# Constant rows, first expert's weights, later weights and the token copy in a fused attention and mixture-of-experts kernel

## The edit

- The constant rows of stack 0 are written by two ACT instructions in slot 19 of step -2, and copied to stacks 1 to 3 by DMAs of SP's queue, two each: stack 1 ahead of the restacking of block half 1, stack 2 behind it, stack 3 in step 0. DVE's eight memsets go. DVE takes the moments of block 0 first. The bias product is a fill of slot 20 of step -2. The gate's weights are loaded later and split by POOL at the end of step -1. SP stores the two pads at the end of step 1 instead of the end.
- Expert 0's weights are loaded at the end of step 15, into buffers of x and stack 0 that are free by then, and merged in step 16: PE updates two units each in slots 4, 12 and 21, DVE adds one slot later and subtracts four slots later, ACT rounds in the same slots. The result lies in what was stack 1. The second part starts without expert 0's loads and merges, with constants shared between the parts, and ACT's table for silu is asked for ahead of the first rows.
- Expert 1's weights are loaded as six units; expert e + 2's as one unit in each early tile of expert e.
- `gates` copies the token numbers into a second buffer without waiting; a new `keep_token` waits for the scatter and copies them to the index list, after `keep_meta` and the unit's low half, just ahead of `y_sum`.

The diff, changed lines only, without renamings and waits of no weight:

```diff
@@ -64,6 +64,8 @@
+BIAS_AT = (-2, 20)
+MERGES = {4: (0, 1), 12: (2, 3), 21: (4, 5)}
@@ -228,7 +236,12 @@
-        CONST = 12
+        CONST = 9
+        w_in = [x[p % XR][:].rearrange("p a d -> p (a d)")[:, h * 512:h * 512 + 512]
+                for p in range(NB - XR, NB - XR + 3) for h in range(2)]
+        w0 = tables["w0"][:].rearrange("p s h t -> p (s h t)")[:, 0:2 * UNITS * 512]\
+            .rearrange("p (h n) -> p h n", h=2)
+        lora_first = stack[0][:, 0].rearrange("p h t -> p (h t)")[:, 0:LORA]
         def ready(fill):
@@ -303,11 +318,40 @@
             def stack_max(b):
-                if b < RING:
-                    sp.wait_ge(stack_const, 2 * (b + 1))
+                if b == 0:
+                    sp.wait_ge(stack_const, 2)
+                elif b < RING:
+                    sp.wait_ge(const_copied[b - 1], 32)
+            def clear():
+                sp.wait_ge(const, CONST)
+                sp.dma_start(dram["y"][TOKENS:TOKENS + FT].rearrange("(a p) d -> p a d", p=P),
+                             padding[:, :, 0:D]).then_inc(pad_stored, 16)
+                sp.dma_start(dram["rows"][EXPERTS * REGION:EXPERTS * REGION + FT].rearrange("(a p) d -> p a d", p=P),
+                             padding[:]).then_inc(pad_stored, 16)
+            def copy_const(k):
+                sp.wait_ge(stack_const, 2)
+                for side, end in ((0, ROW_K), (1, COL_K)):
+                    sp.dma_start(stack[k][ROW_K - 1:end, side], stack[0][ROW_K - 1:end, side])\
+                        .then_inc(const_copied[k - 1], 16)
+            def load_first():
+                sp.wait_ge(st_ready, (2 * NB - 3) * HALF_SLOTS)
+                for g in range(4):
+                    sp.dma_start(lora_first[RANK * g:RANK * g + RANK, :], dram["lora_expert"][g, 0])\
+                        .then_inc(first_loaded, 16)
+                for i, p in enumerate(range(NB - XR, NB - XR + 3)):
+                    sp.wait_ge(x1_stored[p % XR], 32 * (p // XR + 1))
+                    sp.wait_ge(ln["r"]["done"], TT * (p + 1))
+                    sp.dma_start(x[p % XR][:].rearrange("p a d -> p (a d)"),
+                                 dram["w_units"][0][:, 2 * i:2 * i + 2].rearrange("p u n -> p (u n)"))\
+                        .then_inc(first_loaded, 16)
             def store(p, n):
@@ -326,15 +370,17 @@
-            sp.dma_start(gate_w[:], dram["wg"]).then_inc(gate_loaded, 16)
+            sp.dma_start(gate_w[:], dram["wg"]).then_inc(gate_loaded, 16)
+                if q == 0:
+                    copy_const(3)
@@ -353,16 +399,17 @@
+                        copy_const(1)
+                        copy_const(2)
-            sp.wait_ge(const, CONST)
-            sp.dma_start(dram["y"][TOKENS:TOKENS + FT].rearrange("(a p) d -> p a d", p=P),
-                         padding[:, :, 0:D]).then_inc(pad_stored, 16)
-            sp.dma_start(dram["rows"][EXPERTS * REGION:EXPERTS * REGION + FT].rearrange("(a p) d -> p a d", p=P),
-                         padding[:]).then_inc(pad_stored, 16)
+                if q == 1:
+                    clear()
+                if q == NB - 1:
+                    load_first()
@@ -396,12 +443,13 @@
-            pool.wait_ge(gate_loaded, 16)
-            pool.tensor_copy(gate_hi[:], gate_w[:]).then_inc(const, 1)
-            pool.wait_ge(const, 10)
-            pool.tensor_tensor(gate_lo[:], gate_w[:], gate_hi[:], ALU.subtract).then_inc(const, 1)
-            pool.tensor_copy(hold_pool[:, 0:1], ones[:, 0:1]).then_inc(const, 1)
+            def split_gate():
+                pool.wait_ge(gate_loaded, 16)
+                pool.tensor_copy(gate_hi[:], gate_w[:]).then_inc(gate_split, 1)
+                pool.wait_ge(gate_split, 1)
+                pool.tensor_tensor(gate_lo[:], gate_w[:], gate_hi[:], ALU.subtract).then_inc(gate_split, 1)
             def split_ctx(p):
@@ -448,11 +496,13 @@
+                if q == -1:
+                    split_gate()
         @block.tensor
         def _(pe):
-            pe.wait_ge(const, CONST)
+            pe.wait_ge(const, 4)
             def weights(n, c, cols):
@@ -618,7 +675,17 @@
-            run(("bias", 0, 0))
+            def update(u):
+                if u == 0:
+                    pe.wait_ge(first_loaded, 16 * 7)
+                if u > 1:
+                    pe.wait_ge(sum_ready, u - 1)
+                for lhs, rhs, out in lora_product(u):
+                    ins = pe.matmul(s_bank[u % 2][:].rearrange("p n t -> p (n t)")[:, out],
+                                    lora_first[0:LORA_K, lhs], lora_first[0:LORA_K, rhs], start=True, stop=True)
+                ins.then_inc(low_ready, 1)
@@ -630,6 +697,9 @@
+                    if q == NB and u in MERGES:
+                        for w in MERGES[u]:
+                            update(w)
         @block.scalar
         def _(act):
@@ -700,6 +770,19 @@
+            def constants():
+                act.wait_ge(const, 1)
+                for side in range(2):
+                    act.mul(stack[0][ROW_K - 1:COL_K, side],
+                            ones[ROW_K - 1:COL_K, 0:1].unsqueeze(2).to_broadcast([COL_K - ROW_K + 1, HEADS, BT]),
+                            float(side)).then_inc(stack_const, 1)
+            def weights_high(u):
+                act.wait_ge(sum_ready, u + 1)
+                act.copy(w0[:, 0, u * 512:u * 512 + 512], w_in[u]).then_inc(w_hi_ready, 1)
@@ -717,6 +800,8 @@
+                    if (q, u) == (-2, 19):
+                        constants()
@@ -728,6 +813,9 @@
+                    if q == NB and u in MERGES:
+                        for w in MERGES[u]:
+                            weights_high(w)
@@ -868,13 +956,25 @@
-            def constants(k):
-                dve.memset(stack[k][ROW_K - 1:COL_K, 0], 0.0).then_inc(stack_const, 1)
-                dve.memset(stack[k][ROW_K - 1:COL_K, 1], 1.0).then_inc(stack_const, 1)
-            for k in range(RING - 1):
-                constants(k)
+            def add(u):
+                dve.wait_ge(first_loaded, 16 * 7)
+                dve.wait_ge(low_ready, u + 1)
+                dve.tensor_tensor(w_in[u], s_bank[u % 2][:].rearrange("p n t -> p (n t)"), w_in[u], ALU.add)\
+                    .then_inc(sum_ready, 1)
+            def weights_low(u):
+                at = slice(u * 512, u * 512 + 512)
+                dve.wait_ge(w_hi_ready, u + 1)
+                dve.tensor_tensor(w0[:, 1, at], w_in[u], w0[:, 0, at], ALU.subtract).then_inc(w_lo_ready, 1)
+            def first_moments(p):
+                dve.wait_ge(x_loaded[p % XR], 16 * (p // XR + 1))
+                moments("a", p, range(TT), True, True)
+            first_moments(0)
+            scales("a", 0)
@@ -882,9 +982,6 @@
-            dve.wait_ge(*ready(("bias", 0, 0)))
-            dve.tensor_tensor(bias_o[:], of(("bias", 0, 0))[:, 0:D], bias_o[:], ALU.add)\
-                .then_inc(free(("bias", 0, 0))[0], 1)
@@ -901,11 +998,17 @@
-                    if u == 1 and 0 <= q + 2 < NB:
-                        p = q + 2
-                        dve.wait_ge(x_loaded[p % XR], 16 * (p // XR + 1))
-                        moments("a", p, range(TT), True, True)
-                    if u == 2 and 0 <= q + 2 < NB:
+                    elif fill and fill[0] == "bias":
+                        dve.wait_ge(*ready(fill))
+                        dve.tensor_tensor(bias_o[:], of(fill)[:, 0:D], bias_o[:], ALU.add).then_inc(free(fill)[0], 1)
+                    if q == NB:
+                        for w in MERGES.get(u - 1, ()):
+                            add(w)
+                        for w in MERGES.get(u - 4, ()):
+                            weights_low(w)
+                    if u == 1 and 0 < q + 2 < NB:
+                        first_moments(q + 2)
+                    if u == 2 and 0 < q + 2 < NB:
@@ -962,6 +1062,7 @@
+            dve.wait_ge(w_lo_ready, UNITS)
 def lora_product(u):
@@ -1068,15 +1174,18 @@
-            def load_weights(e):
+            def load_lora(e):
-                if e > 1:
+                if e > 2:
-                sp.dma_start(w_in[k][:], dram["w_units"][e]).then_inc(w_loaded[k], 16)
+            def load_unit(e, u):
+                sp.dma_start(w_in[e % 2][:, u, :], dram["w_units"][e][:, u]).then_inc(w_loaded[e % 2], 16)
             def next_rows(T, e):
@@ -1090,11 +1199,12 @@
-                if n == 0 and e + 2 < EXPERTS:
-                    load_weights(e + 2)
+                if e + 2 < EXPERTS:
+                    if n == 0:
+                        load_lora(e + 2)
+                    load_unit(e + 2, n)
-            load_weights(0)
@@ -1102,27 +1212,23 @@
-            load_weights(1)
+            load_lora(1)
+            for u in range(UNITS):
+                load_unit(1, u)
         @block.gpsimd
         def _(pool):
-            pool.memset(ones[:], 1.0).then_inc(const, 1)
+            pool.iota(spare[:], pattern=[[1, 1]], base=TOKENS, channel_multiplier=1).then_inc(const, 1)
```

(44 more changed lines are left out.)

59 lines of the change are left out of this document (39 added, 20 removed).

## What the kernel has to compute

```python
x = x + attention(layernorm(x), ctx, ctx, wq, bq, wk, bk, wv, bv, wo, bo)   # 16 heads of 16
xf = layernorm(x)
scores = softmax(xf @ Wg.T)                       # 8 experts
weights, index = top_k(scores, 2); weights /= weights.sum()
h1 = xf @ W1[e].T + (xf @ A1[e].T) @ B1[e].T + b1[e]      # 512 hidden columns, rank 16
h3 = xf @ W3[e].T + (xf @ A3[e].T) @ B3[e].T + b3[e]
g = silu(h1) * h3
y[e] = g @ W2[e].T + (g @ A2[e].T) @ B2[e].T + b2[e]
x = x + sum over the two chosen experts of weight * y[e]
```

## Baseline

| | us |
|---|---|
| Median of 3 runs | 1504.5 (1492.26 to 1509.11) |
| Profiled execution, its time | 1507.64 |
| Profiled execution, span from first to last instruction | 1505.9 |
| PE busy in it | 1301.9 (86%) |
| DVE busy in it | 1072.9 (71%) |
| ACT busy in it | 841.6 (56%) |
| POOL busy in it | 503.8 (33%) |

### Its profile

The page is one execution under the profiler, slowest core; times in us unless marked ns, Lnnn a source line. Parts: engine busy times, 40 slices in busy tenths (PEclk is TensorE's granted clock), DMA queues, the critical chain, the costliest instruction groups (busy, mean ns, idle before and its releaser), DMA issues. The chain is left out here.

```text
span 1505.9 us, 34471 instructions
## 1 busy us (share of the span) xinstructions
PE 1301.9 (86%) x11773; PEld 964.6 (64%) x11802; DVE 1072.9 (71%) x2951; ACT 841.6 (56%) x1766; POOL 503.8 (33%) x592
## 2 busy tenths in 40 slices
PE   2579889999999999999885199898999899999997
PEld 1246556565665665666553078787877787888886
DVE  6667877778788888888764566665766575767664
ACT  2346757666677676777563155454555454555553
POOL 3111134422244332234222423333333343443443
PEclk9779999889999999999896599999999999999999
DMA  3866645575556665564511654344343434333333
GB/s 119 203 99 115 121 108 133 122 135 100 128 132 131 142 141 108 138 138 104 97 45 57 191 130 96 69 61 103 61 105 57 103 60 106 58 61 60 65 61 53
DMA packets 100061, 154.88 MB, mean 103 GB/s; under 512 B 14528, under 2 KB 86208, under 8 KB 94656
## 3 DMA queue, kind: packets, MB, share of 16 engines
q1 hardware_dynamic: 74032, 117.84, 35.6%
q0 software_dynamic: 25872, 35.01, 13.7%
HBM read 87.10 MB, written 65.18 MB: 101 GB/s over the span
## 5 line engine op out<-in xcount | busy, mean ns | idle before, releaser
L742 DVE TENSOR_REDUCE maxes<-s_bank 128x2 f32<-128x512 f32 x512 | 346.6, 685 | 113.5 <-PE s_bank L586 107.4
L641 ACT ACTIVATE expo<-st_bank 128x512 f32<-128x512 f32 x512 | 299.0, 598 | 70.3 <-PE st_bank L601 67.8
L74 PE MATMUL h_bank<-f_xt_hi,w 128*128 128x256 bf16 x1088 | 298.2, 274 | 8.4 <-issue 6.4
L75 PE MATMUL h_bank<-f_xt_hi,w 128*128 128x256 bf16 x1088 | 298.0, 274 | 0.0
L76 PE MATMUL h_bank<-f_xt_lo,w 128*128 128x256 bf16 x1088 | 297.9, 274 | 0.0
L586 PE MATMUL s_bank<-stack 65*128 65x256 bf16 x1024 | 204.5, 283 | 41.4 <-DVE maxes L742 36.5
L1134 POOL DMA_INDIRECT out_y<-y_out,f_token x136 | 215.4, 1584 | 26.2 <-issue 15.6
L601 PE MATMUL st_bank<-stack 67*128 67x256 bf16 x1024 | 204.0, 282 | 14.4 <-DMA stack<-negmax 10.9
L1256 ACT ACTIVATE y_out<-y_sum,gate 128x256 f32<-128x256 f32 x136 | 61.7, 500 | 241.8 <-DVE y_sum L1348 241.8
L1133 POOL TENSOR_TENSOR f_hold<-f_ones 128x1 f32<-128x1 f32 x136 | 64.0, 470 | 380.8 <-ACT y_out L1256 380.8
L1290 DVE SCALAR_TENSOR_TENSOR act_f<-h_bank,b,silu 128x256 f32<-128x256 f32 x272 | 126.2, 481 | 90.4 <-ACT silu L1226 88.9
...
## 6 DMA issues: line engine op xcount, KB each, us to landing
stack<-qk_scratch SPq DMA_DIRECT2D x256, 128.0 KB, 5.4
...
qk_scratch<-qk SPq DMA_DIRECT2D x32, 512.0 KB, 2.9
...
x<-in_x SPq DMA_DIRECT2D x16, 512.0 KB, 8.1
ctx_in<-in_ctx SPq DMA_DIRECT2D x16, 512.0 KB
...
```

What stands on the lines that cost most here:

```text
L74: pe.matmul(out, lhs_hi, rhs_hi, start=first, stop=False)
L75: pe.matmul(out, lhs_lo, rhs_hi, start=False, stop=False)
L641: act.activation(expo[:, s % E_RING], st_bank[s % 2][:], ACT.Exp, scale=SCALE).then_inc(exp_done, 1)
L742: dve.tensor_reduce(maxes[:, t, h0:h0 + 2], s_bank[r % 2][:], AX_X, ALU.max).then_inc(max_done, 1)
```

## Timing with the edit

Run time went down by 3.0%.

The changed kernel takes 1455.24 us, the median of 4 runs (1446.63 to 1463.37), where the kernel before takes 1500.56 beside it (4 runs, 1492.26 to 1509.11): a ratio of 0.970, 95% interval 0.962 to 0.978. The forecast was 1460, within 1442 to 1484. The profiled execution after takes 1456.07 (span 1454.3), 51.6 less than the one before; the medians differ by 45.3.

The account below looks back on a forecast made before the run. PE was taken to bound undisturbed expert tiles. Prologue -11, last routing +8, front -3.5, experts -37 and end -1 sum to -44.5, giving 1463.1 us on the profiled execution and 1460 as median; range 1442 to 1484.

Parts of the forecast that it names:

- What bounds the kernel: Expert stage: PE bounds an undisturbed tile, 8.51 us with a weight update and 8.30 without; 51 us are lost.
- Prologue, -11: Start to first column scores: earlier moments and xn, maxima's DMA issued sooner; 11 us less, ends -8.4 and -12.2.
- The step that set 7.8 against block 1's xn: Prologue: two ACT constant instructions, 3.9 us each, delay block 1's xn, which starts at 42.6 instead of 47.02.
- Last routing, +8: Last routing with expert 0's merge: PE waits for the load, additions delay the scales; 8 us more, ends +3.6 and +11.
- Front, -3.5: Start of the expert stage: first update waits for expert 1's units, 23.9 us instead of 27.4; ends -1 and -5.
- the 17.6 us: Front: time from SP's first issue to the issue of expert 1's load before, kept as base for the units' issue.
- Experts, -37 of 44: Expert tiles: unit loads and late token copy recover 37 us of 29.7 (whole loads) plus 14 (scatter loop); 25 to 43.
- The end, -1: End of the kernel: the last y_sum no longer waits behind the gate instructions; 1 us less.
- A: Rival: rows in the expert stage stay late for another reason, only some 8 us go there; 1490 us, chance 0.09.
- C: Rival: unit loads beside the scatter lengthen it in 36 updating tiles; slower, 1528 us, chance 0.03.
- D: Rival: the routing's merge is hidden as the load lands before 808; front 0 instead of +4.5, 1456 us, chance 0.12.
- B: Rival: attention blocks shift in clock; all slow 1496 us, none 1445; chance 0.05 mostly slow, 0.06 none.

Follow-up runs that it names:

- dveconst: The changed kernel with stack 0's constant rows set by two VectorE memsets, not two ScalarE multiplications; median 1456.1 us, ratio 0.970 to the kernel before.
- early: The changed kernel with expert 0's weights loaded at the end of the last attention step but one; median 1450.5 us, ratio 0.964 to the kernel before.
- nomerge: The whole change without expert 0's merge in the last routing, experts 0 and 1 loaded whole in the front; median 1454.7 us, ratio 0.966 to before.
- token: The kernel before with only the token copy put last in the gates; median 1469.1 us, ratio 0.974 to the kernel before.
- units: The kernel before with only the weights of experts 2 to 7 loaded by unit, one a tile; median 1480.6 us, ratio 0.983 to before.

## Afterwards

### Why the prediction was right or wrong

- **What bounds the kernel**: right. PE bounds an undisturbed tile, 8.52 and 8.30 as in the earlier trace rows, and all but the boundaries run at that now.
- **Prologue, -11**: it was -11.8. xn came at 15.09 (forecast 16.3), ACT's two instructions took 7.11 us together (taken as 7.8; the 7.2 given beside it was nearer), xn of block 1 at 40.8 (42.6), row scores at 43.9 (46), column scores at 75.0 (76). The run `dveconst` shows that ACT's 7.1 us cost next to nothing at the column scores, which wait for the maxima's place on SP's queue. The step that set 7.8 against block 1's xn was sound but decided nothing; the end rests on the DMA, as the same paragraph says. That some of it is lost again in the loop's first two blocks wasn't foreseen. The row of the Trainium skill that is set against the edit there ("ScalarE: Activation LUTs", Rules for kernel authors) names multiplies, which this edit uses, and not copies.
- **Last routing, +8**: +7.7, by the mechanism named: PE's wait in front of the heads was 4.53 (forecast some 5). `early`, in which the load has landed in time, keeps 3.1 of the 7.7 (forecast for that case 3.6).
- **Front, -3.5**: the first update came 6.2 sooner. The mechanism was right and the size wasn't. Three terms were too large: the 17.6 us kept the issue of expert 0's loads, so that the seven pads began 5.5 us after the first one, and now it is 3.7; the seven took 8.25 us, not 9.82, and the lora loads 1.86, not 2.3. So the last unit was issued 16.2 us after the first pad, not 19.9; its flight was 4.9, taken as 4. PE's wait in tile 0 was 4.94, forecast as 8 or so. "I expect nothing from the merge in the routing by itself" was on the right side: `nomerge` shows a loss of 5.3. The shared constants and ACT's early table weren't tried by themselves.
- **Experts, -37 of 44**: -42.4, near the upper end of 43. The discount for rows that would still be late wasn't needed. The mechanism of the earlier trace rows was right. The split wasn't: the text booked 29.7 us to the whole loads and 14 to the loop, as if each edit brought its own. The token copy alone takes back 38.2, and whole loads cost 4.7 beside it.
- **The end, -1**: -1.4.
- **Rivals**: A fell with the waits for rows. C is refuted in sign: on top of the token copy, units gain 4.7 us. The rule of the Trainium skill that the prediction set against them ("DMA: Bandwidth & Descriptors", Rules for kernel authors: coalesce small transfers) doesn't hold here: units gained 21.2 us alone and 4.7 behind the token copy. D fell with the wait of 4.53. B is real in kind: the loop's 706 to 746 us over profiled executions is a spread about as large as the experts' term. Kernels whose code up to there is the same (before, `token` and `units`) differ by 12.3, so not all of it is an edit's.
- **The sum**: between the two profiled executions it was -51.6, where the sum said -44.5: experts 5.4 and front 1.8 more than forecast. The median, 1455.2, is only 4.8 below the forecast of 1460. As much can come from the loop's clock, so that this is so near is partly luck; the terms are borne out by their own stretches.
